# One decoder block: the normalising of each step's residual moved from VectorE to GpSimd

**Profile.** The page is one execution under the profiler, slowest core; times in us unless marked ns, Lnnn a source line. Parts: engine busy times, 40 slices in busy tenths (PEclk is TensorE's granted clock), DMA queues, the critical chain, the costliest instruction groups (busy, mean ns, idle before and its releaser), DMA issues.

```text
span 204.7 us, 5137 instructions
## 1 busy us (share of the span) xinstructions
PE 185.0 (90%) x1836; PEld 152.3 (74%) x1836; DVE 149.4 (73%) x442; ACT 108.6 (53%) x232; POOL 91.7 (45%) x144
## 2 busy tenths in 40 slices
PE   6789968979999979999887699999999999999993
PEld 2489636858888868877675477788888888888882
DVE  7689758799998869999988739666557554555554
ACT  8565564777777757776566547422245223223220
POOL 7643342553222216665566654554444333344200
PEclk9999999999999999999999959999999999999999
DMA  4926877666776457774655540000000001000001
GB/s 97 260 38 138 187 167 171 132 139 139 142 150 135 107 114 151 160 157 99 143 155 159 168 144 2 0 5 0 0 0 3 0 0 51 3 0 0 0 3 51
DMA packets 32834, 18.27 MB, mean 89 GB/s; under 512 B 22738, under 2 KB 31130, under 8 KB 32810
## 3 DMA queue, kind: packets, MB, share of 16 engines
q1 hardware_dynamic: 32810, 17.95, 38.3%
HBM read 11.35 MB, written 5.77 MB: 84 GB/s over the span
## 4 chain that ended last, share of the span: by engine, by line
PE 46%; DMA 19%; DVE 19%; issue 6%; SPq 4%; POOL 4%; ACT 1%; DVEq 0%
PE bank_t L501 7%; PE bank_r L501 7%; DMA scratch<-parts_x 7%; DMA k_rows<-scratch 7%; DVE neg_max L802 5%; DMA scratch<-parts 4%; PE bank_b L487 4%; PE bank_b L489 4%; PE bank_b L488 4%; PE bank_a L488 3%; PE bank_a L489 3%; PE bank_a L487 3%; PE bank_r L457 3%; POOL rstd L1057 3%; SPq L298 3%
## 5 line engine op out<-in xcount | busy, mean ns | idle before, releaser
L802 DVE TENSOR_REDUCE neg_max<-bank_a 128x4 f32<-128x512 f32 x64 | 42.8, 683 | 8.1 <-PE bank_a L419 4.1
L730 ACT ACTIVATE probs<-bank_b 128x512 f32<-128x512 f32 x64 | 38.0, 597 | 11.4 <-PE bank_b L436 9.8
L674 ACT ACTIVATE silu_sb<-bank_a 128x512 f32<-128x512 f32 x16 | 9.6, 598 | 35.0 <-PE bank_a L489 35.0
L419 PE MATMUL bank_a<-k_rows,q_rows 96*128 96x128 bf16 x256 | 24.5, 220 | 3.9 <-DMA k_rows<-scratch 3.1
L1124 POOL TENSOR_SCALAR_AFFINE_SELECT probs<-probs 128x512 f32<-128x512 f32 x32 | 20.7, 654 | 12.2 <-ACT probs L730 12.1
L436 PE MATMUL bank_b<-q_rows,k_rows 96*128 96x128 bf16 x256 | 25.4, 224 | 0.0
L419 PEld LDWEIGHTS bank_a<-k_rows,q_rows 96*128 96x128 bf16 x256 | 16.6, 98 | 9.8 <-DMA k_rows<-scratch 4.9
L436 PEld LDWEIGHTS bank_b<-q_rows,k_rows 96*128 96x128 bf16 x256 | 19.2, 101 | 4.7 <-issue 0.6
L1091 POOL TENSOR_SCALAR w_hi<-w_sb 128x512 fp32r<-128x512 f32 x14 | 8.7, 625 | 31.1 <-PE bank_b L489 31.1
L914 DVE TENSOR_TENSOR hid<-bank_a,silu_sb 128x512 f32<-128x512 f32 x16 | 11.0, 689 | 11.2 <-ACT silu_sb L674 11.2
L914 DVE TENSOR_TENSOR hid<-bank_b,silu_sb 128x512 f32<-128x512 f32 x16 | 11.1, 692 | 11.2 <-ACT silu_sb L674 11.2
(11 more groups left out here) (149 smaller groups left out, 428.0 us busy)
## 6 DMA issues: line engine op xcount, KB each, us to landing
q_rows<-scratch SPq DMA_DIRECT2D x16, 192.0 KB, 3.7
k_rows<-scratch SPq DMA_DIRECT2D x16, 192.0 KB, 4.0
w_sb<-in_L_ffn_w_dram SPq DMA_DIRECT2D x12, 256.0 KB, 3.3
scratch<-parts SPq DMA_DIRECT2D x8, 320.0 KB, 3.8
scratch<-parts_x SPq DMA_DIRECT2D x8, 320.0 KB, 4.4
q_rows<-fresh_rows SPq DMA_DIRECT2D x8, 72.0 KB
ctx_sb<-in_ctx_dram SPq DMA_DIRECT2D x1, 512.0 KB, 4.6
res<-in_x_dram SPq DMA_DIRECT2D x1, 256.0 KB, 4.0
```

What stands on the lines that cost most here:

```text
L419: mm = pe.matmul(bank[:, j * P:(j + 1) * P], q_rows[:, b, h, :], k_rows[:, b, h, :], start=(n < NB or j == 0), stop=(n < NB), skip_group_c ...
L674: act.activation(silu_sb[:, c, :], up_banks[c][0][:, :], ACT.Silu).then_inc(silu_done, 1)
L730: act.activation(probs[:, u % PR, :], bank_b[u % 2][:, :], ACT.Exp, scale=SCALE)\
L802: dve.tensor_reduce(neg_max[:, n % 2, g * GH:(g + 1) * GH], bank_a[u % 2][:, :].rearrange("p (h k) -> p h k", h=GH), AX.X, ALU.max, negate ...
```

**Timings so far.**

| | before |
|---|---|
| time, median of 3 (lowest to highest) | 205.21 us (203.01 to 206.49) |
| profiled execution: time, span | 206.44 us, 204.7 us |
| busy: TensorE, VectorE, ScalarE, GpSimd | 90%, 73%, 53%, 45% |
| xn on VectorE (L792), 24 times | 10.7 us busy, 5.3 us idle before, 5.1 of it until GpSimd's rstd (L1057) |
| rstd on GpSimd (L1057), 17 of one column | 9.5 us busy, mean 562 ns |
| chain of waits, shares of the span | TensorE 46%, DMA 19%, VectorE 19%, issue 6%, GpSimd 4% |
| granted TensorE clock in 40 slices | 0.9 or more in all but slice 24 (117.7 to 122.8 us), there 0.5 |

**Computes.**

```python
# x, ctx: (8, 128, 128) float32; 16 heads of 8; 8 experts with 256 hidden, the best 2 per token
x = x + self_attention(layernorm(x))                  # rotary embedding, not causal; w_qkv, w_proj, b_proj
x = x + cross_attention(layernorm(x), ctx, ctx)       # causal, with a mask; Wq, Wk, Wv, Wo
x = x + moe(layernorm(x))                             # logits = xt @ w_gate; top 2; silu(xt @ w1) * (xt @ w3) @ w2
# layernorm(x) = (x - mean) / sqrt(var + 1e-5), over the last axis
```

**Change tried.** The 16 calls of `normalise` in the steps leave VectorE's group 1. GpSimd does the same arithmetic in group 0, directly behind the rstd that it has just written, with the same waits; it also waits for the residual itself. The eight at the start stay on VectorE.

```diff
@@ VectorE, in the loop over steps and groups
-                    if g == 1:
-                        if n >= 2:
-                            dve.wait_ge(rstd_done, NG + n - 1)
-                            if n >= 4:
-                                dve.wait_ge(xT_ready, n - 3)
-                            normalise(xn[:, n % 2, :], res[:, (n - 2) % NB, :], NB + n - 2, xn_done)
@@ GpSimd, in the same loop
                     if g == 0 and n >= 2:
                         inverse_std(slice(NB + n - 2, NB + n - 1), NG + n - 1)
+                        pool.wait_ge(rstd_done, NG + n - 1)
+                        pool.wait_ge(res_done, n - 1)
+                        if n >= 4:
+                            pool.wait_ge(xT_ready, n - 3)
+                        slot = NB + n - 2
+                        pool.tensor_scalar(xn[:, n % 2, :], res[:, (n - 2) % NB, :], mv[:, slot, 0:1],
+                                           rstd[:, slot:slot + 1], ALU.subtract, ALU.mult).then_inc(xn_done, 1)
```

**Predicted.** The prediction saw gain in the causal half, where the chain of waits runs through VectorE, limited by scratch traffic up to the last k_rows read: 1.7 + 1.3 + 0.5 = 3.5 us, 205.2 - 3.5 = 201.7 us, range 198.5 to 204.8.

**Effect.** New time over old: 1.0065, so slower.

The changed kernel took 205.74 us (median of 16 runs, 205.29 to 206.83) against 204.81 us for the kernel before (16 runs beside it, 203.01 to 206.49): ratio 1.0065, 95% interval 1.0041 to 1.0089. It is slower by a little, where 201.7 us (198.5 to 204.8) was forecast. The two profiled executions stand the other way round, 205.62 us after and 206.44 us before, because that of before is one of its slowest; so the traces are compared stage by stage here, and not by their ends.

The account below looks back on a forecast made before the run.

Parts of the forecast that it names:

- GpSimd should need 0.3 to 0.46 us.: Time of one 128x128 xn on GpSimd, taken from rows of 463 ns (tensor-tensor) and 625 ns (tensor-scalar four times the size).
- xn is not later than now.: Causal steps: GpSimd needs no signal from another engine between rstd and xn, and at 45% busy has room.
- The 0.5 us hoped for from a wait for rstd near 45 us: Ahead of the cross half's first scratch writes: a wait for rstd there may give 0.5 us.
- 0.92 us per step leave VectorE's queue.: Causal half, 85 to 116 us: up to 0.35 us waiting for rstd plus 0.57 us until the next maximum saved per step.
- 1.7 + 1.3 = 3.0 us: Causal half: 1.7 us won before the last k_rows read's first use, 1.3 us in two steps behind it (0.9, about 0.4).
- The pace of the DRAM traffic as the limit: Until the last k_rows read, scratch writes and reads set the pace; only 1.7 us can be won before its use at 105.49.
- The granted clock near 120 us: TensorE idles longer, a second slice falls to clock 0.5: gain eaten, 207 us; if the drop vanishes, 199 us.

**Why the prediction was wrong.**

**The main cause.** The change made the kernel 0.65% slower because normalising 128x128 takes 0.80 us on GpSimd and 0.34 us on an idle VectorE, and in the early steps TensorE, whose next instruction is the transpose of that tile, stands and waits for it. A step there took 5.25 to 5.5 us, bound by TensorE's own work, and takes 5.54 to 5.7 us, bound by the loop rstd, xn, transpose, queries, next residual, rstd. From step 2 to step 7 that is 28.04 against 26.76 us, while TensorE's busy time is nearly the same (25.60 and 25.49 us): what is added is waiting.

With GpSimd normalising in steps 2 to 7 alone the kernel took 206.81 us, 0.85% over the kernel before (0.52 to 1.18%); with GpSimd normalising in steps 8 to 17 alone it took 205.03 us, the same as before (0.17% under to 0.42% over). So with the early steps left alone the change cost nothing that was measured. It is the delay of xn that costs there, and not the added work: with the same operation added on GpSimd beside the old one on VectorE, steps 3 to 7 took 21.22 us against 21.38 before; with the operation on GpSimd shortened by 0.15 us, steps 2 to 7 took 27.33 us, 0.71 less.

The early steps (1.3 us lost), the stretch behind the last rstd (0.5 lost) and steps 9 to 14 (0.6 won) add up to 1.2 us; 0.65% is 1.3 us (0.8 to 1.8). Steps 7 to 9 and 14 to 17 are left out of this sum: they differ by 0.4 to 0.5 us between two traces of the kernel before. The waits of TensorE in the whole kernel after, and in the kernel before (us in total, times, longest):

```profile
PE bank_t L576 <- POOL xn L1128: 7.6, 13, 1.3
```

```profile
PE bank_t L576 <- DVE xn L792: 4.7, 6, 1.1
```

**"GpSimd should need 0.3 to 0.46 us."** This estimate of xn's time on GpSimd is the step that failed first. It was worked out from a tensor-tensor of the same size (463 ns) and a tensor-scalar of four times the size (625 ns). The operation took 798 ns, and with constants in place of the two scalars per partition still 648 ns. So the time of another form, scaled by its columns, was no estimate of this one. The Trainium skill, GPSIMD Engine Reference, section 4.1, keeps elementwise work on VectorE, and calls GpSimd about 2 times slower with two inputs and roughly at line rate with one; here, with one tensor input, 798 against 341 ns is 2.3 times, so the measurement decides.

**"xn is not later than now."** This fell with the estimate. In an early step the transpose of xn started 1.25 us behind the start of rstd before and 1.64 us after. GpSimd started xn 0.69 us behind it, so with the 0.46 us of the estimate xn would have been done at 1.15 us, and the transpose, which started 0.15 us behind the end of xn, at about 1.3 us, nearly as before. The forecast looked only at the causal steps, where VectorE has a wait and a stretched operation of its own (0.35 and 0.65 us); even there the transpose went from 1.38 to 1.62 us behind rstd. In the early steps, which the prediction left aside as paced by DRAM reads and writes, there was no slack. The 0.5 us hoped for from a wait for rstd near 45 us did not come either: that step took 5.54 us against 5.38.

**"0.92 us per step leave VectorE's queue."** Half right. VectorE did come to the reciprocal of a causal step 0.86 us sooner behind the transposes that it reads, and filling the freed slot again with a spare normalising lengthened steps 9 to 14 from 29.85 to 32.86 us: the relief is worth up to 3.0 us (the granted clock was 0.92 in the longer one and 1.00 in the other, and its part was not separated). But the same operation added on GpSimd beside the old one on VectorE lengthened those steps from 30.45 to 32.72 us: GpSimd's work costs 2.3 us there. Only 0.6 us of gain is left, where 1.7 + 1.3 = 3.0 us were forecast for about this stretch. The cost comes back on VectorE itself. Its groups between the rstd of steps 9 and 14, in the kernel after:

```profile
L802 DVE TENSOR_REDUCE neg_max<-bank_a 128x4 f32<-128x512 f32 x18 | 11.9, 680 | 0.7 <-PE bank_a L423 0.7
L810 DVE CAST neg_max_h<-neg_max 128x16 bf16<-128x16 f32 x5 | 2.7, 550 | 0.0
L811 DVE TENSOR_TENSOR neg_max_h<-neg_max,neg_max_h 128x16 bf16<-128x16 f32 x5 | 2.6, 525 | 0.2
...
L852 DVE TENSOR_TENSOR attn_o<-bank_m,rden 128x128 f32<-128x128 f32 x5 | 1.5, 291 | 0.2
```

Before, the two small operations on neg_max_h took 273 and 314 ns; their ten together went from 3.0 to 5.3 us. Removing xn took operations of 3.0 us off VectorE, yet its busy time in the stretch was 27.64 us before and 27.57 us after.

**The pace of the DRAM traffic as the limit.** It was forecast that the last read of k_rows allows a gain of only 1.7 us before its use. In the kernel after the read was issued at 96.89 and used at 105.18, 8.3 us later, so it set nothing there. Before, TensorE did wait for such reads near 74 us: steps 7 to 9 took 12.87 and 12.35 us in two traces, 11.68 with the change. So a part of what the early steps lose is given back in some executions. How much in a usual one stays open, since both traced executions of before (206.44 and 205.88 us) lie above its median.

**The end.** From the last rstd to the end it took 69.5 to 69.6 us in the four traces in which VectorE makes the last xn, 70.0 to 70.1 us in the three in which GpSimd makes it in 0.80 us, and 69.88 us in the one in which GpSimd needs 0.65 us. So 0.4 to 0.5 us are lost there in the same way, to waiting for xn. The last transpose of xn in the kernel before, 1.01 us behind the start of rstd (135.16):

```profile
136.17 0.33 PE L576 MATMUL bank_t<-consts,xn 128*128 128x128 f32 x1
```

and in the kernel after, 1.54 us behind it (133.81):

```profile
135.35 0.33 PE L576 MATMUL bank_t<-consts,xn 128*128 128x128 f32 x1 [0.59 <-POOL xn L1128]
```

The granted clock near 120 us, named as the danger, differed between two traces of one and the same kernel; steps 14 to 17, where it falls, took 19.1 to 21.4 us in an order that fits neither the change nor its parts, and what they add is left open.

**What to carry to other kernels.**

When an operation moves to a slower engine, ask in every stage who waits for its result, and count the longer duration there, before counting what the first engine saves: here the six early steps lost about twice what the five causal steps 9 to 14 won, and with the early steps left alone that gain was still gone by the end. Take the price of an operation on GpSimd from a row of the same form and size, or measure it; scaling another form was too low by a factor of 1.7 to 2.7. Work given to GpSimd in a stretch bound by VectorE is not free for VectorE: test it by adding the operation as a spare, without moving anything.

**What the runs showed of the hardware that was not expected.**

- A tensor-scalar of 128x128 (subtract, then multiply, float32) took 798 ns on GpSimd with two scalars per partition and 648 ns with two constants, while one of 128x512 with two constants (multiply twice, into another format) took 618 ns. What of the form makes this was not separated.
- Small VectorE operations between tiles in SBUF (128x16: a cast, a subtraction of two tiles, a tensor-scalar) took 0.16 to 0.18 us in steps 3 to 7, and far longer when they met a GpSimd operation: 0.66 us beside one of 0.63, and in step 2 of the kernel with the spare operation on GpSimd a cast took 1.26 us (from 46.74 to 48.00) beside one of 1.26 (46.69 to 47.95); the maxima (678, 675 and 680 ns) and the product with the reciprocal (292 and 291 ns), which read PSUM, were not stretched. The Trainium skill, Advanced Engine Details and Errata, sections Mode Summary and GPSIMD Details, says that VectorE's second SBUF port is shared with GpSimd, and that operations of VectorE in a two-port mode or with two SBUF inputs conflict with it. The traces agree in that only operations on SBUF are stretched; whether those with one input ran in a two-port mode no row shows. The price, 2.3 us over five steps for five added GpSimd operations of 0.80 to 0.87 us, is this case's.
